# Two groups of expert tiles in one transfer: 512 KB loads and stores, two held each way

## The chip, the cores and the metric

The kernel runs on 1 core of one Trainium2 chip. The metric is the time of one execution on the device in microseconds (us); of several runs the median counts. The core has a matrix engine (PE, TensorE; its weight loads are listed as PEld), a vector engine (DVE), an activation engine (ACT), GpSimd (POOL) and a sync engine (SP). In this kernel SP issues all plain transfers, in the order in which they are written; POOL issues the indirect ones, which move rows to and from addresses that a table gives. All of them run on the core's 16 DMA engines.

## The reference

The input x is (4, 1024, 128) in float32, so there are 4096 tokens of width 128. Four residual blocks follow one another, each on a layernorm of x: a linear attention with a feed-forward part, a mixture of experts, a causal attention, and the same mixture of experts again. The change lies in the mixture, which is computed twice:

```python
logits = x @ router_w.T + expert_bias[None, :]          # 160 experts
top_w, top_idx = jax.lax.top_k(jax.nn.sigmoid(logits), 8)
top_w = top_w / (jnp.sum(top_w, -1, keepdims=True) + 1e-09) * 2.5
h1 = jax.nn.silu(jnp.einsum('th,eih->eti', x, w_gate))   # inner width 64
routed = jnp.einsum('eti,ehi->th', h1 * combine.T[:, :, None], w_down)
shared = jax.nn.silu(x @ w_gate_shared.T) @ w_down_shared.T
```

The kernel computes an expert for those tokens alone that chose it.

## The kernel before, in words

The stages run one after another, with a barrier between them; their names begin the names of their tiles. `a`, `f` and `m0_` to `m3_` are the first attention, its feed-forward part and the routing, batch by batch; `m` is the first pass through the experts; `b` and `B` are the causal attention of the two halves of the tokens; `n0`, `n1` the second routing and `n` the second pass through the experts.

**Slots.** Each half of the tokens (2048) has 16384 pairs of a token and a chosen expert. A tile is 64 slots of one expert. The first 160 tiles of a half belong to the experts in order; the rows that do not fit there go to 256 further tiles, whose experts the routing plans at run time (dynamic tiles). A group is 8 tiles, 512 rows, 256 KB; a half has 20 static and 32 dynamic groups. POOL scatters the normalised rows of 512 B to their slots in device memory (`Scatter`, L907, `slots_in`), one indirect transfer per tile of 128 tokens and choice. After the experts POOL gathers the results (`Gather.issue`, L931) from `slots_out` by the same table into a ring of four token tiles (`RING`), and DVE weighs and adds them to x (`Gather.add`, L951 to L956). POOL asks for the rows of a fifth token tile only when DVE has added the first.

**Experts** (`experts`, L1317 and on). For each half SP waits for its scatter, issues the loads of the first `DEEP` = 4 groups, and then in turn waits until PE has transposed a group's rows (`x_turned`) and loads the group four further on, waits until the group's result is in SBUF (`y_ready`) and stores it (L1344, L1349). So the load of group i + 5 stands on SP behind the store of group i. In a slot region partition p holds 4 consecutive rows of 128 floats: 2 KB in one piece.

PE's order is up(n), turn(n + 1), down(n - 1): eight multiplications with the gate weights (L1402), four transposes of the next group (L1389), eight multiplications with the down weights of the group before (L1413). ACT takes the transposed rows (L1434), applies silu (L1440) and takes the result (L1446). For dynamic groups DVE copies the eight experts' weights to one of `STAGED` = 4 buffers (L1471) once the dynamic group four earlier has gone down. In the second half of a stage DVE also adds a gathered token tile after the dynamic groups 8, 11, 14, ... 29, and the rest behind the last one.

`group_order` (L887) sets the order: 8 static groups first (`LEAD`), then three or two dynamic groups and one static one in turn, 52 in all.

POOL in a stage: it sends what is left of the second half's scatter, waits for it, then waits until all results of the first half are stored, and gathers that half's 16 token tiles (128 transfers); in `n` it also gathers the second half's behind them. In `m` the second half's are gathered during the stage `b`.

Of the kernel before, what the change touches and what calls it, by code (L numbers as in the profile page):

```python
# [9 lines left out]
ALU = mybir.AluOpType  # L10
# [3 lines left out]
P = 128  # L14
BATCH, SEQ, DM = 4, 1024, 128
# [26 lines left out]
EXPERTS, TOPK, INTER = 160, 8, 64  # L42
ROUTED_SCALE = 2.5
HALVES = 2
ROWS = 64
GROUP = 8
TURNS = GROUP * ROWS // P
TPH = TILES // HALVES
HALF_TOKENS = TPH * P
STATIC_GROUPS = EXPERTS // GROUP  # L50
DYN_TILES = HALF_TOKENS * TOPK // ROWS
OWNERS = DYN_TILES // P
DYN_GROUPS = DYN_TILES // GROUP
HALF_GROUPS = STATIC_GROUPS + DYN_GROUPS
GROUP_SLOTS = GROUP * ROWS
HALF_SLOTS = HALF_GROUPS * GROUP_SLOTS
LEAD = 8
CHUNKS = 4
CHUNK = EXPERTS // CHUNKS
# [2 lines left out]
SEND_A_STEP = (1, 2, 1, 1, 2, 1, 1, 2, 1, 1, 2, 1)  # L62
COMBINE_STEPS = (3, 7)
COMBINES = len(COMBINE_STEPS)
DEEP = 4
STAGED = 4
RING = 4
PICKED = 32768.0
LATER_SLOTS = float(ROWS * (EXPERTS - 1))
PER_EXPERT = 256.0  # L70
ZERO_FILLS = 13
assert HALF_SLOTS % (ZERO_FILLS * P) == 0 and HALF_GROUPS % DEEP == 0 and TPH * P * TOPK == DYN_TILES * ROWS and OWNERS == 2 and DYN_TILES == OWNERS * P
assert LEAD <= STATIC_GROUPS and CHUNK % GROUP == 0 and ROWS == INTER == P // 2 and TOPK * TPH % BPH == 0


# [810 lines left out]
def group_order():  # L886


    order, g = [(g, None) for g in range(LEAD)], LEAD
    for d in range(DYN_GROUPS):  # L890
        order.append((STATIC_GROUPS + d, d))
        if (g - LEAD + 1) * DYN_GROUPS <= (d + 1) * (STATIC_GROUPS - LEAD):
            order.append((g, None))
            g += 1
    return order


# [72 lines left out]
def route(nc, stage, G, W, h, first, tiles, xn, xn_free=None, send=None, loads=None):  # L970
# [9 lines left out]
    with Memory(nc, stage) as m:  # L980
# [25 lines left out]
        key_i, expert_i, slot_i, low = (m.sbuf(n, [P, TPB, TOPK], I32) for n in ("key_i", "expert_i", "slot_i", "low"))  # L1006
# [120 lines left out]
        def _(dve):  # L1127
# [102 lines left out]
            def find_places(w):  # L1230


                dve.wait_ge(ranked, w + 1)
                over, key = logits[:, w, :, :], probs[:, w, :, :]
                within = ps_lo[:].rearrange("p a (b e) -> p (a b) e", b=2)[:, :, 0:EXPERTS]
                early = G.old_delta if resumed else delta
                nc.vector.scalar_tensor_tensor(over, within, PICKED + ROWS, early[:].unsqueeze(1).to_broadcast([P, TPB, EXPERTS]),
                                               ALU.is_ge, ALU.mult)
                if resumed:
                    nc.vector.tensor_tensor(key, within, more[:].unsqueeze(1).to_broadcast([P, TPB, EXPERTS]), ALU.is_ge)  # L1240
                    nc.vector.drain()
# [12 lines left out]
                nc.vector.tensor_scalar(slot_i[:], key_i[:], 8, None, ALU.logical_shift_right)  # L1254
                nc.vector.tensor_scalar(expert_i[:], key_i[:], 255, None, ALU.bitwise_and)
                nc.vector.drain()
                nc.vector.tensor_scalar(low[:], slot_i[:], float(ROWS), LATER_SLOTS, ALU.is_ge, ALU.mult)
                nc.vector.tensor_scalar(to, expert_i[:], float(ROWS), None, ALU.mult)
                nc.vector.drain()
                nc.vector.tensor_tensor(to, to, low[:], ALU.max)  # L1260
                nc.vector.drain()
                nc.vector.tensor_tensor(slot_i[:], slot_i[:], to, ALU.add)
                nc.vector.drain()
                nc.vector.tensor_scalar(low[:], slot_i[:], P - 1, 2, ALU.bitwise_and, ALU.logical_shift_left)
                nc.vector.tensor_scalar(to, slot_i[:], 7, 3, ALU.logical_shift_right, ALU.bitwise_and)
                nc.vector.drain()
                nc.vector.tensor_scalar(slot_i[:], slot_i[:], ~(GROUP_SLOTS - 1), None, ALU.bitwise_and)
                nc.vector.tensor_tensor(to, to, low[:], ALU.bitwise_or)
                nc.vector.drain()
                nc.vector.tensor_tensor(to, to, slot_i[:], ALU.bitwise_or)  # L1270
# [45 lines left out]
def experts(nc, stage, G, S, scatter, out=None):  # L1316
# [1 line left out]


    with Memory(nc, stage) as m:  # L1320
        rows = m.sbuf("rows", [P, DEEP, TURNS, DM])
        xT = m.sbuf("xT", [P, 2, HALF])
        staged_w = m.sbuf("staged_w", [P, STAGED, GROUP, INTER + DM])
        hT = m.sbuf("hT", [P, 2, GROUP // 2, ROWS])
        y = m.sbuf("y", [P, DEEP, TURNS, DM])
        psX = m.psum("psX", [P, 2, HALF])
        psH = m.psum("psH", [P, 2, HALF])
        psY = m.psum("psY", [P, 2, 2, HALF])
        gather = Gather(nc, G, 0, m)
        flat = "p j d -> p (j d)"  # L1330
        src, dst = ([s.rearrange("(g p j) d -> g p (j d)", p=P, j=TURNS) for s in slots] for slots in (G.slots_in, G.slots_out))
        order = group_order()
        dynamic_at = [i for i, (_, d) in enumerate(order) if d is not None]
        rows_landed = [m.sem(f"rows_landed{i}") for i in range(DEEP)]
        stored = [m.sem(f"stored{i}") for i in range(DEEP)]
        x_turned, xT_ready, staged, up_done, hT_ready, down_done, y_ready, out_stored = (m.sem(n) for n in (
            "x_turned", "xT_ready", "staged", "up_done", "hT_ready", "down_done", "y_ready", "out_stored"))
        block = m.block()

        @block.sync  # L1340
        def _(sp):
            def load(h, i):
                n = h * HALF_GROUPS + i
                sp.dma_start(rows[:, n % DEEP, :, :].rearrange(flat), src[h][order[i][0]]).then_inc(rows_landed[n % DEEP], 16)  # L1344

            def store(h, i):
                n = h * HALF_GROUPS + i
                sp.wait_ge(y_ready, n + 1)
                sp.dma_start(dst[h][order[i][0]], y[:, n % DEEP, :, :].rearrange(flat)).then_inc(stored[n % DEEP], 16)  # L1349

            for h in range(HALVES):
                sp.wait_ge(S.scattered[h], 16 * TPH * TOPK)
                for i in range(DEEP):
                    load(h, i)
                for i in range(HALF_GROUPS):
                    if i + DEEP < HALF_GROUPS:
                        sp.wait_ge(x_turned, h * HALF_GROUPS + i + 1)
                        load(h, i + DEEP)
                    store(h, i)
            for s in stored:  # L1360
                sp.wait_ge(s, 16 * HALVES * HALF_GROUPS // DEEP)
            if out is not None:
                for b in range(BATCH):
                    sp.wait_ge(gather.added, TPB * (b + 1))
                    sp.dma_start(out[b].rearrange("(t p) d -> p t d", p=P), G.x[:, b, :, :]).then_inc(out_stored, 16)
                sp.wait_ge(out_stored, 16 * BATCH)

        @block.gpsimd
        def _(pool):
            scatter(TPH * TOPK - scatter.sent)  # L1370
            pool.wait_ge(S.scattered[1], 16 * TPH * TOPK)
            for h in range(HALVES if out is not None else 1):
                for s in stored:
                    pool.wait_ge(s, 16 * (h + 1) * HALF_GROUPS // DEEP)
                gather.issue(pool, TPH * TOPK)

        @block.tensor
        def _(pe):
# [3 lines left out]
                return slice(at, at + INTER)  # L1382

            def turn_rows(n):
                pe.wait_ge(rows_landed[n % DEEP], 16 * (n // DEEP + 1))
                if n >= 2:
                    pe.wait_ge(xT_ready, n - 1)
                for j in range(TURNS):
                    last = nc.tensor.transpose(psX[:, n % 2, j * P:(j + 1) * P], rows[:, n % DEEP, j, :], G.ident[:])  # L1389
                last.then_inc(x_turned, 1)  # L1390

            def up(n, g, d, ahead):
# [36 lines left out]
        def _(act):  # L1429
# [11 lines left out]

            def take_y(n):
                act.wait_ge(down_done, n + 1)
                if n >= DEEP:
                    act.wait_ge(stored[n % DEEP], 16 * (n // DEEP))
                nc.scalar.activation(y[:, n % DEEP, :, :].rearrange("p (q j) d -> p j q d", j=2),  # L1446
                                     psY[:, n % 2, :, 0:2 * DM].rearrange("p j (q d) -> p j q d", d=DM), ACT.Copy).then_inc(y_ready, 1)

            for h in range(HALVES):
# [658 lines left out]
```

## Time and profile before

| what | us |
|---|---|
| median of 3 runs | 2786.57 |
| lowest, highest run | 2781.81, 2813.83 |
| the profiled execution, as timed | 2792.29 |
| its span in the trace | 2790.2 |

Over the span PE is busy 68%, DVE 58%, ACT 38% and POOL 47%, and the DMA engines move 99 GB/s in the mean. These are shares of a program with many unlike stages; the change touches the two stages `m` (from about 977 to 1275 us) and `n` (from about 2276 us to the end), and what it is worth is read there, from what waits for what. Granted clock is the share of 2.4 GHz that TensorE was granted: 1.0 is 2.4 GHz, 0.5 is 1.2 GHz.

### The profile page before, as it was taken

The numbers are of one execution on the slowest core, as the hardware profiler recorded it, in microseconds if no ns is written. First come the engines' busy times: TensorE is split into PE (matmuls) and PEld (weight loads), VectorE is DVE, ScalarE is ACT, GpSimd is POOL, SyncE is SP. The second block draws the span as 40 slices with busy tenths as digits, with TensorE's granted clock in tenths as the row PEclk, the third lists the DMA queues.
The fourth block names the chain that finished last, engine by engine and source line by source line (L and its number), as shares of the span: only waits on it lengthen the run. The fifth ranks groups of instructions, "written<-read, shape, count | busy, mean of one in ns | idle before, by whom it ended". The sixth has DMA issues, their size and how long they took to land. (4 is left out here: it accounts for less than half of the span.)

```text
span 2790.2 us, 45283 instructions
## 1 busy us (share of the span) xinstructions
PE 1884.7 (68%) x15785; PEld 1088.3 (39%) x15785; DVE 1605.8 (58%) x4501; ACT 1073.3 (38%) x2010; POOL 1307.9 (47%) x1345
## 2 busy tenths in 40 slices
PE   5897597498498378852888886439988658477000
PEld 3455355256256256531333332214443336355000
DVE  5467557647647644564766663847676364237222
ACT  0153254144144066641255554114556426356000
POOL 0033165366366272772234343003556327777776
PEclk8998699699699589985677876557899769789555
DMA  9200000000003977862321100071121488478221
GB/s 378 102 1 2 12 22 12 27 26 12 26 27 68 192 251 241 268 199 95 70 56 41 40 24 23 4 174 49 48 64 33 85 185 273 159 239 259 58 60 53
DMA packets 140685, 276.18 MB, mean 99 GB/s; under 512 B 29766, under 2 KB 45382, under 8 KB 137126
## 3 DMA queue, kind: packets, MB, share of 16 engines
q1 hardware_dynamic: 107692, 206.12, 25.5%
q0 software_dynamic: 32768, 67.17, 8.2%
q8 instruction: 127, 2.08, 0.3%
q14 instruction: 98, 0.80, 0.1%
HBM read 146.77 MB, written 126.03 MB: 98 GB/s over the span
## 5 line engine op out<-in xcount | busy, mean ns | idle before, releaser
L907 POOL DMA_INDIRECT slots_in<-g_xs,g_place x384 | 383.2, 998 | 305.4 <-ACT B_pT L1898 102.4
L931 POOL DMA_INDIRECT g_xs<-slots_out,g_place x256 | 249.1, 973 | 201.9 <-ACT b_pT L1898 79.4
L931 POOL DMA_INDIRECT r_xs<-slots_out,g_place x256 | 251.8, 983 | 102.4 <-issue 66.7
L1920 DVE TENSOR_REDUCE B_peak<-B_psM 128x1 f32<-128x512 f32 (+3 forms) x384 | 189.6, 549 | 87.0 <-PE B_psM L1778 46.0
L1920 DVE TENSOR_REDUCE b_peak<-b_psM 128x1 f32<-128x512 f32 (+3 forms) x384 | 192.1, 550 | 82.5 <-PE b_psM L1778 52.7
L1898 ACT ACTIVATE b_pT<-b_psE 128x512 f32<-128x512 f32 (+3 forms) x384 | 164.4, 491 | 177.4 <-PE b_psE L1791 176.3
L1898 ACT ACTIVATE B_pT<-B_psE 128x512 f32<-128x512 f32 (+3 forms) x384 | 161.8, 495 | 153.8 <-PE B_psE L1791 152.3
L1471 DVE COPY n_staged_w<-wgd 128x192 f32 x512 | 106.8, 279 | 157.0 <-PE n_psY L1413 146.3
L907 POOL DMA_INDIRECT slots_in<-r_xs,g_place x128 | 125.1, 977 | 112.4 <-POOLq L93 70.9
L1471 DVE COPY m_staged_w<-wgd 128x192 f32 x512 | 105.1, 276 | 117.7 <-PE m_psY L1413 105.3
L1773 PE MATMUL b_psM<-b_kS,b_qS 72*128 72x384 bf16 (+3 forms) x320 | 121.3, 392 | 44.6 <-DMA b_kS<-k_parts 20.8
L1773 PE MATMUL B_psM<-B_kS,B_qS 72*128 72x384 bf16 (+3 forms) x320 | 113.5, 370 | 46.3 <-DMA B_kS<-k_parts 39.6
L1389 PE MATMUL n_psX<-g_ident,n_rows 128*128 128x128 f32 x416 | 75.1, 308 | 86.3 <-DMA n_rows<-slots_in 86.0
L1791 PE MATMUL b_psE<-b_qS,b_kS 75*128 75x512 bf16 (+3 forms) x384 | 123.5, 398 | 13.8 <-ACT b_pT L1898 11.3
L1434 ACT ACTIVATE n_xT<-n_psX 128x512 f32<-128x512 f32 x104 | 62.1, 598 | 137.6 <-PE n_psX L1389 137.4
L1791 PE MATMUL B_psE<-B_qS,B_kS 75*128 75x512 bf16 (+3 forms) x384 | 110.8, 362 | 4.8 <-ACT B_pT L1898 2.8
L1803 PE MATMUL b_psV<-b_pT,b_vb 128*32 128x512 f32 (+3 forms) x768 | 104.2, 622 | 10.7 <-POOL b_pT L1745 10.4
L1389 PE MATMUL m_psX<-g_ident,m_rows 128*128 128x128 f32 x416 | 72.6, 300 | 51.7 <-DMA m_rows<-slots_in 51.5
L1803 PE MATMUL B_psV<-B_pT,B_vb 128*32 128x512 f32 (+3 forms) x768 | 87.9, 531 | 17.0 <-POOL B_pT L1745 16.7
L467 PE MATMUL a__psA<-a_wk,a_xnT 128*128 128x512 f32 x128 | 67.7, 655 | 45.7 <-POOL a__v L428 45.7
L1434 ACT ACTIVATE m_xT<-m_psX 128x512 f32<-128x512 f32 x104 | 62.2, 598 | 93.2 <-PE m_psX L1389 93.0
L435 POOL TENSOR_TENSOR a__fold<-a__sq 128x512 f32<-128x512 f32 x32 | 41.8, 1305 | 107.3 <-ACT a__sq L606 107.3
(472 smaller groups left out, 4550.3 us busy)
## 6 DMA issues: line engine op xcount, KB each, us to landing
slots_in<-g_xs SPq DMA_DIRECT2D x26, 1024.0 KB
m_rows<-slots_in SPq DMA_DIRECT2D x104, 256.0 KB
slots_out<-m_y SPq DMA_DIRECT2D x104, 256.0 KB
n_rows<-slots_in SPq DMA_DIRECT2D x104, 256.0 KB
slots_out<-n_y SPq DMA_DIRECT2D x104, 256.0 KB
wgd<-in_w_downT SPq DMA_DIRECT2D x16, 1280.0 KB, 17.7
wgd<-in_w_gateT SPq DMA_DIRECT2D x8, 1280.0 KB, 15.8
slots_in<-g_xs,g_place POOLq DMA_INDIRECT x384, 2.2
```

Of the source, the lines that this page charges most:

```text
L435: nc.gpsimd.tensor_tensor(fold2[:, t % 2, :, :], squares[:, :, 0:DH // 2], squares[:, :, DH // 2:], ALU.add).then_inc(halved, 1)
L467: last = nc.tensor.matmul(psA[:, w, :], xT[:, t * P:(t + 1) * P], wk[:, w * HALF:(w + 1) * HALF], start=True, stop=True)
L907: self.nc.gpsimd.indirect_dma_start(self.G.slots_in[self.h], bass.IndirectOffsetOnAxis(self.G.place[:, TPH * self.h + t, k:k + 1], 0), sel ...
L931: self.nc.gpsimd.indirect_dma_start(self.rows(i)[:, k, :], None, self.G.slots_out[t // TPH], bass.IndirectOffsetOnAxis(self.G.place[:, t, ...
L1389: last = nc.tensor.transpose(psX[:, n % 2, j * P:(j + 1) * P], rows[:, n % DEEP, j, :], G.ident[:])
L1434: nc.scalar.activation(xT[:, n % 2, :], psX[:, n % 2, :], ACT.Copy).then_inc(xT_ready, 1)
L1471: last = nc.vector.tensor_copy(staged_w[:, d % STAGED, j, :], G.wgd[:].rearrange("p e i -> p (e i)")[:, bass.ds(e[j] * (INTER + DM), INTER ...
L1773: last = nc.tensor.matmul(psM[:, bank, 0:edge], qS[0:STACK, g, h, qt * P:(qt + 1) * P], kS[0:STACK, g, h, kh * HALF:kh * HALF + edge], sta ...
L1791: nc.tensor.matmul(psE[:, j % BANKS, q0:HALF], kS[0:STACK + 3, g, h, kt * P:(kt + 1) * P], qS[0:STACK + 3, g, h, half * HALF + q0:(half + ...
L1803: last = nc.tensor.matmul(psV[32 * h:32 * h + 32, half, q0:HALF], vb[:, kt, g * HG + h, :], pT[:, e % KEPT, h, q0:HALF], start=(kt == 0), ...
L1898: nc.scalar.activation(pT[:, e % KEPT, h, q0:HALF], psE[:, j % BANKS, q0:HALF], ACT.Exp, scale=SCALE).then_inc(e_taken, 1)
L1920: nc.vector.reduce_max(to, psM[:, bank, 0:size], AX.X).then_inc(m_taken, 1)
```

## The change

Two consecutive groups of the order become a pair, moved by one transfer of 512 KB. Rows and results of two pairs are held instead of four groups, so the SBUF they take is the same. In a slot region partition p now holds 8 consecutive rows, 4 KB in one piece; the table of places is computed with other constants in as many DVE instructions. SP waits for both groups of a pair, PE waits for a landing at the first group of a pair alone, and so does ACT for a store that frees its buffer. The order takes two dynamic groups and two static ones in turn, since a pair has to lie in one piece.

```diff
-GROUP_SLOTS = GROUP * ROWS
-HALF_SLOTS = HALF_GROUPS * GROUP_SLOTS
+PAIR = 2
+PAIR_SLOTS = PAIR * GROUP * ROWS
+HALF_PAIRS = HALF_GROUPS // PAIR
+HALF_SLOTS = HALF_PAIRS * PAIR_SLOTS
-DEEP = 4
+DEEP = 2
@@ group_order
-    for d in range(DYN_GROUPS):
-        order.append((STATIC_GROUPS + d, d))
-        if (g - LEAD + 1) * DYN_GROUPS <= (d + 1) * (STATIC_GROUPS - LEAD):
-            order.append((g, None))
-            g += 1
+    for d in range(0, DYN_GROUPS, PAIR):
+        order += [(STATIC_GROUPS + d + i, d + i) for i in range(PAIR)]
+        if (g - LEAD + PAIR) * DYN_GROUPS <= (d + PAIR) * (STATIC_GROUPS - LEAD):
+            order += [(g + i, None) for i in range(PAIR)]
+            g += PAIR
@@ find_places
-                nc.vector.tensor_scalar(low[:], slot_i[:], P - 1, 2, ALU.bitwise_and, ALU.logical_shift_left)
-                nc.vector.tensor_scalar(to, slot_i[:], 7, 3, ALU.logical_shift_right, ALU.bitwise_and)
+                nc.vector.tensor_scalar(low[:], slot_i[:], P - 1, 3, ALU.bitwise_and, ALU.logical_shift_left)
+                nc.vector.tensor_scalar(to, slot_i[:], 7, PAIR * TURNS - 1, ALU.logical_shift_right, ALU.bitwise_and)
@@ experts
-        rows = m.sbuf("rows", [P, DEEP, TURNS, DM])
+        rows = m.sbuf("rows", [P, DEEP, PAIR * TURNS, DM])
...
-                n = h * HALF_GROUPS + i
-                sp.wait_ge(y_ready, n + 1)
-                sp.dma_start(dst[h][order[i][0]], y[:, n % DEEP, :, :].rearrange(flat)).then_inc(stored[n % DEEP], 16)
+                n = h * HALF_PAIRS + i
+                sp.wait_ge(y_ready, PAIR * (n + 1))
+                sp.dma_start(dst[h][order[PAIR * i][0] // PAIR], y[:, n % DEEP, :, :].rearrange(flat)).then_inc(stored[n % DEEP], 16)
...
-                for i in range(HALF_GROUPS):
-                    if i + DEEP < HALF_GROUPS:
-                        sp.wait_ge(x_turned, h * HALF_GROUPS + i + 1)
+                for i in range(HALF_PAIRS):
+                    if i + DEEP < HALF_PAIRS:
+                        sp.wait_ge(x_turned, PAIR * (h * HALF_PAIRS + i + 1))
                         load(h, i + DEEP)
                     store(h, i)
...
-                pe.wait_ge(rows_landed[n % DEEP], 16 * (n // DEEP + 1))
+                pair, first = n // PAIR, TURNS * (n % PAIR)
+                if n % PAIR == 0:
+                    pe.wait_ge(rows_landed[pair % DEEP], 16 * (pair // DEEP + 1))
...
-                if n >= DEEP:
-                    act.wait_ge(stored[n % DEEP], 16 * (n // DEEP))
+                pair, first = n // PAIR, TURNS * (n % PAIR)
+                if n % PAIR == 0 and pair >= DEEP:
+                    act.wait_ge(stored[pair % DEEP], 16 * (pair // DEEP))
```

SP at the start of stage `m`, before (semaphores go by the name that their number had first: `a1_proj_landed` counts transposed groups, `a1_feats` results that are ready):

```order
L1344 DMA m_rows<-slots_in 128x512 [waits g_m_scattered0]
L1344 DMA m_rows<-slots_in 128x512 x3
L1344 DMA m_rows<-slots_in 128x512 [waits a1_proj_landed]
L1349 DMA slots_out<-m_y 128x512 [waits a1_feats]
L1344 DMA m_rows<-slots_in 128x512 [waits a1_proj_landed]
L1349 DMA slots_out<-m_y 128x512 [waits a1_feats]
```

SP at the same place, now (`a1_ident_made` counts transposed groups, `a1_folded` results; lines stand two further down):

```order
L1346 DMA m_rows<-slots_in 128x1024 [waits g_m_scattered0]
L1346 DMA m_rows<-slots_in 128x1024
L1346 DMA m_rows<-slots_in 128x1024 [waits a1_ident_made]
L1351 DMA slots_out<-m_y 128x1024 [waits a1_folded]
L1346 DMA m_rows<-slots_in 128x1024 [waits a1_ident_made]
L1351 DMA slots_out<-m_y 128x1024 [waits a1_folded]
```

A load of two groups still stands behind the store of the pair three earlier, and each wait is for the second group of a pair.

PE in stage `m`, third to fifth group, before (`a1_x_landed2`, `a1_x_landed3` and `a1_cleared` tell of landed rows, `a1_fold_done` of transposed rows in SBUF, `a1_x_turned` of silu's result):

```order
L1389 MATMUL m_psX<-g_ident,m_rows 128x128 [waits a1_fold_done,a1_x_landed3]
L1389 MATMUL m_psX<-g_ident,m_rows 128x128 x3
L1413 MATMUL m_psY<-wgd,m_hT 64x128 [waits a1_x_turned]
L1413 MATMUL m_psY<-wgd,m_hT 64x128 x7
L1402 MATMUL m_psH<-m_xT,wgd 64x64 [waits a1_x_turned,a1_fold_done]
L1402 MATMUL m_psH<-m_xT,wgd 64x64 x7
L1389 MATMUL m_psX<-g_ident,m_rows 128x128 [waits a1_fold_done,a1_cleared]
L1389 MATMUL m_psX<-g_ident,m_rows 128x128 x3
```

PE there, now (`a1_x_landed2` is the landing, `a1_zeros_made` transposed rows in SBUF, `a1_proj_landed` silu's result):

```order
L1393 MATMUL m_psX<-g_ident,m_rows 128x128 [waits a1_zeros_made,a1_x_landed2]
L1393 MATMUL m_psX<-g_ident,m_rows 128x128 x3
L1417 MATMUL m_psY<-wgd,m_hT 64x128 [waits a1_proj_landed]
L1417 MATMUL m_psY<-wgd,m_hT 64x128 x7
L1406 MATMUL m_psH<-m_xT,wgd 64x64 [waits a1_proj_landed,a1_zeros_made]
L1406 MATMUL m_psH<-m_xT,wgd 64x64 x7
L1393 MATMUL m_psX<-g_ident,m_rows 128x128 [waits a1_zeros_made]
L1393 MATMUL m_psX<-g_ident,m_rows 128x128 x3
```

The transposes of a pair's second group wait for no landing of their own any more; the multiplications between stand as they stood.

## Rows read from the trace of the kernel before

**Rows 1.** Engines by stretch: start:end, length, busy us (instructions) each, PEclk, DMA share, GB/s.
```profile
1000.00:1060.00 60.00, 50.15 (x936) 36.85 (x927) 28.31 (x134) 40.90 (x78) 45.23 (x47) 0.97 0.87 278
1062.00:1098.00 36.00, 32.96 (x632) 24.39 (x632) 17.66 (x98) 27.18 (x52) 0.00 (x0) 1.00 0.76 250
1112.00:1220.00 108.00, 86.00 (x1582) 63.51 (x1583) 67.29 (x248) 69.17 (x132) 79.91 (x81) 0.96 0.83 261
2300.00:2400.00 100.00, 82.71 (x1451) 60.96 (x1446) 46.97 (x224) 63.35 (x121) 76.24 (x78) 0.91 0.84 268
2460.00:2560.00 100.00, 84.01 (x1520) 61.54 (x1512) 65.55 (x246) 66.53 (x127) 73.42 (x75) 0.95 0.85 272
...
2420.00:2440.00 20.00, 0.00 (x0) 0.00 (x0) 0.00 (x0) 0.00 (x0) 13.22 (x14) 0.50 0.14 44
```

**Rows 2.** POOL in order of time: start us, us, instruction, [idle before, releaser].
```profile
1103.79 0.98 POOL L931 DMA_INDIRECT g_xs<-slots_out,g_place  x1 [44.55 <-DMA slots_out<-m_y]
...
1142.71 0.94 POOL L931 DMA_INDIRECT r_xs<-slots_out,g_place  x1 [0.31 <-issue]
1147.66 0.95 POOL L931 DMA_INDIRECT g_xs<-slots_out,g_place  x1 [4.00 <-DVE g_x L956]
...
1271.93 0.94 POOL L931 DMA_INDIRECT r_xs<-slots_out,g_place  x1 [0.30 <-issue]
...
2445.33 1.00 POOL L931 DMA_INDIRECT g_xs<-slots_out,g_place  x1 [1.52 <-DMA slots_in<-r_xs,g_place]
...
2489.85 0.96 POOL L931 DMA_INDIRECT g_xs<-slots_out,g_place  x1 [4.32 <-DVE g_x L956]
...
2779.06 0.96 POOL L931 DMA_INDIRECT r_xs<-slots_out,g_place  x1 [0.31 <-issue]
```

**Rows 3.** DVE in order of time, second half of `m`.
```profile
1184.17 1.72 DVE L1471 COPY m_staged_w<-wgd 128x192 f32 x8 [2.94 <-PE m_psY L1413]
...
1188.73 0.29 DVE L956 TENSOR_TENSOR g_x<-g_x,g_xs 128x128 f32<-128x128 f32 x1
```

**Rows 4.** Chain that ended last, in `n`: start us, us, what.
```profile
2445.09 2.48 DMA n_rows<-slots_in
...
2465.71 0.67 PE n_psX L1389 x4
...
2468.02 4.29 DMA n_rows<-slots_in
2472.35 0.66 PE n_psX L1389 x4
...
2474.72 4.69 DMA n_rows<-slots_in
2479.45 0.66 PE n_psX L1389 x4
```

**Rows 5.** PE and SP in order of time, an undisturbed cycle in `m`.
```profile
1003.04 0.66 PE L1389 MATMUL m_psX<-g_ident,m_rows 128*128 128x128 f32 x4
...
1005.00 0.65 PE L1389 MATMUL m_psX<-g_ident,m_rows 128*128 128x128 f32 x4
...
1006.94 0.32 SPq L1349 DMA_DIRECT2D slots_out<-m_y  x1
...
1007.30 0.46 SPq L1344 DMA_DIRECT2D m_rows<-slots_in  x1
```

**Rows 6.** PE in order of time, before the clock rose.
```profile
984.37 1.12 PE L1389 MATMUL m_psX<-g_ident,m_rows 128*128 128x128 f32 x4
...
987.22 1.12 PE L1389 MATMUL m_psX<-g_ident,m_rows 128*128 128x128 f32 x4
```

**Rows 7.** SP's DMA queue from 24 to 86 us: packets, MB, share of 16 engines' time.
```profile
DMA packets 3619, 26.38 MB, mean 425 GB/s; under 512 B 400, under 2 KB 400, under 8 KB 400
...
q1 hardware_dynamic: 3617, 26.36, 101.1%
```

**Rows 8.** The same from 1062 to 1098 us.
```profile
DMA packets 4896, 8.99 MB, mean 250 GB/s; under 512 B 547, under 2 KB 547, under 8 KB 4889
...
q1 hardware_dynamic: 4889, 8.89, 74.6%
```

More of the change, by code:

```diff
@@ L71 @@
 ZERO_FILLS = 13
-assert HALF_SLOTS % (ZERO_FILLS * P) == 0 and HALF_GROUPS % DEEP == 0 and TPH * P * TOPK == DYN_TILES * ROWS and OWNERS == 2 and DYN_TILES == OWNERS * P
+assert HALF_SLOTS % (ZERO_FILLS * P) == 0 and HALF_PAIRS % DEEP == 0 and DYN_GROUPS % PAIR == 0 and STATIC_GROUPS % PAIR == 0 and TPH * P * TOPK == DYN_TILES * ROWS and OWNERS == 2 and DYN_TILES == OWNERS * P
 assert LEAD <= STATIC_GROUPS and CHUNK % GROUP == 0 and ROWS == INTER == P // 2 and TOPK * TPH % BPH == 0
@@ L1263, in find_places @@
                 nc.vector.drain()
-                nc.vector.tensor_scalar(low[:], slot_i[:], P - 1, 2, ALU.bitwise_and, ALU.logical_shift_left)
-                nc.vector.tensor_scalar(to, slot_i[:], 7, 3, ALU.logical_shift_right, ALU.bitwise_and)
+                nc.vector.tensor_scalar(low[:], slot_i[:], P - 1, 3, ALU.bitwise_and, ALU.logical_shift_left)
+                nc.vector.tensor_scalar(to, slot_i[:], 7, PAIR * TURNS - 1, ALU.logical_shift_right, ALU.bitwise_and)
                 nc.vector.drain()
-                nc.vector.tensor_scalar(slot_i[:], slot_i[:], ~(GROUP_SLOTS - 1), None, ALU.bitwise_and)
+                nc.vector.tensor_scalar(slot_i[:], slot_i[:], ~(PAIR_SLOTS - 1), None, ALU.bitwise_and)
                 nc.vector.tensor_tensor(to, to, low[:], ALU.bitwise_or)
@@ L1324, in experts @@
         hT = m.sbuf("hT", [P, 2, GROUP // 2, ROWS])
-        y = m.sbuf("y", [P, DEEP, TURNS, DM])
+        y = m.sbuf("y", [P, DEEP, PAIR * TURNS, DM])
         psX = m.psum("psX", [P, 2, HALF])
@@ L1330, in experts @@
         flat = "p j d -> p (j d)"
-        src, dst = ([s.rearrange("(g p j) d -> g p (j d)", p=P, j=TURNS) for s in slots] for slots in (G.slots_in, G.slots_out))
+        src, dst = ([s.rearrange("(g p j) d -> g p (j d)", p=P, j=PAIR * TURNS) for s in slots] for slots in (G.slots_in, G.slots_out))
         order = group_order()
@@ L1342, in load @@
             def load(h, i):
-                n = h * HALF_GROUPS + i
-                sp.dma_start(rows[:, n % DEEP, :, :].rearrange(flat), src[h][order[i][0]]).then_inc(rows_landed[n % DEEP], 16)
+                n = h * HALF_PAIRS + i
+                sp.dma_start(rows[:, n % DEEP, :, :].rearrange(flat), src[h][order[PAIR * i][0] // PAIR]).then_inc(rows_landed[n % DEEP], 16)
             def store(h, i):
-                n = h * HALF_GROUPS + i
-                sp.wait_ge(y_ready, n + 1)
-                sp.dma_start(dst[h][order[i][0]], y[:, n % DEEP, :, :].rearrange(flat)).then_inc(stored[n % DEEP], 16)
+                n = h * HALF_PAIRS + i
+                sp.wait_ge(y_ready, PAIR * (n + 1))
+                sp.dma_start(dst[h][order[PAIR * i][0] // PAIR], y[:, n % DEEP, :, :].rearrange(flat)).then_inc(stored[n % DEEP], 16)
             for h in range(HALVES):
@@ L1360, in _ @@
             for s in stored:
-                sp.wait_ge(s, 16 * HALVES * HALF_GROUPS // DEEP)
+                sp.wait_ge(s, 16 * HALVES * HALF_PAIRS // DEEP)
             if out is not None:
@@ L1373, in _ @@
                 for s in stored:
-                    pool.wait_ge(s, 16 * (h + 1) * HALF_GROUPS // DEEP)
+                    pool.wait_ge(s, 16 * (h + 1) * HALF_PAIRS // DEEP)
                 gather.issue(pool, TPH * TOPK)
@@ L1388, in turn_rows @@
                 for j in range(TURNS):
-                    last = nc.tensor.transpose(psX[:, n % 2, j * P:(j + 1) * P], rows[:, n % DEEP, j, :], G.ident[:])
+                    last = nc.tensor.transpose(psX[:, n % 2, j * P:(j + 1) * P], rows[:, pair % DEEP, first + j, :], G.ident[:])
                 last.then_inc(x_turned, 1)
@@ L1443, in take_y @@
                 act.wait_ge(down_done, n + 1)
-                if n >= DEEP:
-                    act.wait_ge(stored[n % DEEP], 16 * (n // DEEP))
-                nc.scalar.activation(y[:, n % DEEP, :, :].rearrange("p (q j) d -> p j q d", j=2),
+                pair, first = n // PAIR, TURNS * (n % PAIR)
+                if n % PAIR == 0 and pair >= DEEP:
+                    act.wait_ge(stored[pair % DEEP], 16 * (pair // DEEP))
+                nc.scalar.activation(y[:, pair % DEEP, first:first + TURNS, :].rearrange("p (q j) d -> p j q d", j=2),
                                      psY[:, n % 2, :, 0:2 * DM].rearrange("p j (q d) -> p j q d", d=DM), ACT.Copy).then_inc(y_ready, 1)
```

## The prediction

> **What bounds the kernel now.** I first looked for the time in the two expert stages that sets their ends, then for what sets the pace inside them.
>
> POOL in order of time [rows 2] shows the ends. In `m` POOL stands idle for 44.55 us until the last store of the first half has landed, then gathers from 1103.79 to 1271.93 us, and with that the stage is over. In `n` it begins at 2445.33, as soon as the second half's scatter has landed, and gathers without a longer pause until 2779.06, at the end of the program. So three things count: how long the first half of `m` takes, and in `m` and `n` whether the gathers are held up while the second half runs. They are held up once: after 4 token tiles POOL waits 4.00 and 4.32 us for DVE's first addition, since the ring is full. Otherwise POOL runs, but with little to spare: a token tile costs it 8 x 1.26 = 10.1 us, so the fifth addition is due about 40.4 us after 1147.66, at 1188.1, and it ends at 1188.73 + 0.29 = 1189.0 [rows 2, 3]. DVE comes to it behind a copy that waited 2.94 us for PE. What slows PE in the second halves therefore reaches POOL. The first half of `n` does not count: its engines stand still from 2420 to 2440 us [rows 1] while POOL scatters.
>
> The pace inside is in the table by stretches [rows 1]. ACT has three instructions a group, so 78 in 60 us are 26 groups: 2.31 us each while POOL scatters; 2.08 with POOL idle; 2.45, 2.48 and 2.36 in the other stretches. An undisturbed cycle takes 1.96 us (1003.04 to 1005.00, [rows 5]). The rest is waiting for rows: the chain of waits in `n` goes from a transpose at 2465.71 to a load's issue at 2468.02, over 4.29 us of DMA to the transpose at 2472.35, three groups on; the next turn of this loop has 4.69 us of DMA and ends at 2479.45 [rows 4]. They take 6.64 and 7.10 us for 3 groups, 2.21 and 2.37 each, 2.29 in the mean. The engine's part of the loop is 2.31 and 2.37 us, the same as from 1005.00 to 1007.30 [rows 5]. So a load may take 3 x 1.96 - 2.30 = 3.58 us before PE waits, and takes 4.49 in the mean. The loop is of waiting, not of bytes: a load with nothing ahead of it takes 2.48 us [rows 4].
>
> **The change part by part.** *The loop.* The load of pair p + 2 is issued behind the store of pair p - 1, which needs the result of group 2p - 1. That is one cycle later after the pair's first transpose than now: 2.34 + 1.96 = 4.30 us. In return a turn serves 4 groups. A load may take 4 x 1.96 - 4.30 = 3.54 us, as much as now; beyond that every microsecond is shared by 4 groups instead of 3. But the transfer is twice as long, and a group cannot begin before all of it has landed.
>
> *The price of a transfer.* No transfer of this stage has 4 KB pieces. Zeros were written in 8 KB pieces: 101.1% of 16 engines over 62 us are 1003 us, for 3617 - 400 = 3217 pieces 312 ns each [rows 7]. In the stretch without POOL 74.6% over 36 us are 430 us for 4889 - 547 = 4342 pieces of 2 KB, 99 ns each [rows 8]. On the line between, 4 KB take 170 ns (an estimate from these two); an engine moves 8 pieces of a transfer, so one of 512 KB keeps it 0.57 us longer. Bounds of a pair's load, from issue to transpose: from below, 2.48 alone, 0.57 for its own length and 8 x 0.170 for the store ahead less the 0.36 us between their issues (1006.94 to 1007.30, [rows 5]), which is 4.05; from above, today's 4.49 and 2 x 8 x 0.099 if a 4 KB piece costs as much as two and store and load both count, which is 6.07. Nearest is today's load under the same scatters and gathers. I add its own 0.57 alone, since at this pace fewer transfers are queued: 5.06, which is also the middle of the ends. The loop is then (4.30 + 5.06) / 4 = 2.34 us a group against 2.29, **0.05 more**; the ends give 2.09 and 2.59, 0.20 less and 0.30 more.
>
> Pieces of 2 KB cost 48 ns a KB and pieces of 8 KB 39 [rows 7, 8], a fifth at most. The Trainium skill (Perfetto Trace Analysis, DMA Optimizations) puts more on this: putting small transfers together, 2 KB to 4 or 8 KB, can raise throughput very much. By that rule the pair's load would come near its lower bound, and the sum would be that of the first rival.
>
> *First half of `m`.* The first 8 groups run on rows loaded ahead, or while PE's cycle is 2.85 us (984.37 to 987.22, [rows 6]), which covers the loop; 44 x 0.05 = 2.2 us. The first load and the last store are longer by 0.57 each: 1.1. Together **3.3**.
>
> *Second halves of `m` and `n`.* The first load stands behind the last store: 1.1. The latest addition is the fifth: it stands behind the copy for dynamic group 20, whose buffer is free once dynamic group 16 has gone down, the 31st of the order before and now alike. 30 x 0.05 = 1.5. **2.6** in each stage, if all of it reaches POOL. The first addition needs the 13th group instead of the 14th, which takes back a cycle where POOL waits. Its pauses, less the 0.30 us that each of its instructions has ahead [rows 2], bound any gain here to 3.7 and 4.0 us.
>
> *At nothing.* 26 loads and 26 stores fewer a half on SP, 0.32 to 0.46 us each [rows 5]: SP waits most of the time, and without that cover it would only gain. Four or six dynamic groups in a row instead of three: a copy takes 1.72 us [rows 3] against a cycle of 1.96 or more, and an addition fits into the two static groups; without this cover PE would wait about 2 us in each run of six. ACT waits for a store when it comes to a pair's buffer again: three cycles after the store's issue less its own 0.6 us, at 2.34 a group 6.4 us, more than a load's 5.06; a store that took longer would hold ACT by the excess. The scattered rows of an expert lie 4 KB apart instead of 2: the bound is that POOL's own pace of 1.26 us stands, as it waits for no landing.
>
> The **sum** is 3.3 + 2.6 + 2.6 = 8.5 us. The profiled execution took 2792.3 (its span and 2.1 us around it), so 2800.8; it lies 5.7 above the median of the runs, so I say **2795**.
>
> **The rivals.** *Larger pieces pay.* At 4.05 us for a pair's load the loop is 2.09: 44 x 0.20 less in the first half of `m`, 8.8, plus 1.1, and POOL's pauses of 3.7 and 4.0 gone: 15.4 less, 2771. For it: DMA is 0.83 to 0.87 busy [rows 1], so a fifth less would empty the queues. Against it: with POOL idle it is 0.76 and PE waits little.
>
> *The transfer counts in full.* At 6.07 the loop is 2.59: 13.2 + 1.1, and twice 9.0 + 1.1, 34.5 more: 2821. It speaks for it that the store stands directly ahead on the same queue.
>
> *PE's clock falls* (the other side). PE now waits in one piece at every pair. At 1.2 GHz its own cycle is 2.85 us [rows 6], longer than the loop, so the clock decides as soon as it stays there. It costs 44 x (2.85 - 2.22) = 28 us in the first half of `m` (2.22 is the mean of 26 groups at 2.31 and 18 at 2.08), 30 x (2.85 - 2.45) = 12 and 30 x (2.85 - 2.36) = 15 in the second halves, and 3.3 at their ends: 58 more, 2845. For it: the stretch at 2.48 us a group has a granted clock of 0.91, the one at 2.08 has 1.00 [rows 1]. Against it: 0.91 is still 2.4 GHz for most of it, at a longer cycle than I forecast.
>
> *The pieces do not grow,* if a row of 4 KB were moved as two of 2: that is the second rival's price.
>
> **How the numbers follow.** The forecast's own case (a load of 4.7 to 5.6 us; 2.25 to 2.48 a group, about 1 less to 23 more; 2786 to 2810) has 0.56; larger pieces pay 0.22; the transfer in full, or pieces that do not grow, 0.13; the clock 0.09. The range is 2770 to 2832: it takes in both bounds of the load and leaves out most of the clock's case and either tail. A change of 2%, 56 us, is about what a measurement of this kernel can tell from none, as its three runs lie 32 us apart. Slower by over 2% is reached by most of the clock's case alone, 0.06; faster by over 2% by none of them, as all that could go is 44 x (2.22 - 1.96) = 11 us in the first half of `m` and the two pauses, 0.02; within 2%, 0.92.
>
> **What would show it.** Transposes that wait for rows only at every second group, with 4.7 to 5.6 us from a load's issue to its transpose; four groups a turn in 9.4 us; the first gather of `m` some 3 us later after the stage's start; POOL's pauses in the second halves at the first and the fifth addition. It is wrong if the granted clock in these stretches falls below 0.9, if ACT waits for a store, or if PE waits for DVE's copies.

## The result and the profile after

In 28 runs of each the median went from 2794.96 to 2812.34 us, 17.4 more. The ratio over all runs is 1.0079 with a 95% interval of 1.0059 to 1.0099, some 22 us. The change costs 0.8%: less than 2%, but not nothing. The profiled execution took 2808.59 us (span 2806.4) against 2792.29: 16.3 more, where 8.5 had been forecast. The runs of one kernel lie up to 36 us apart, and each trace is one execution: what follows divides the difference of two executions, and a piece of it can be chance.

The engines by stretch after the change (columns as in [rows 1]):

```profile
1000.00:1060.00 60.00, 49.95 (x904) 36.73 (x900) 28.09 (x136) 39.33 (x75) 43.26 (x45) 0.94 0.79 269
1062.00:1098.00 36.00, 30.79 (x565) 22.69 (x565) 16.19 (x91) 24.46 (x47) 0.00 (x0) 0.95 0.66 231
1112.00:1220.00 108.00, 87.45 (x1578) 64.55 (x1576) 62.07 (x236) 68.58 (x131) 79.25 (x81) 0.94 0.77 255
2300.00:2400.00 100.00, 79.74 (x1448) 58.77 (x1444) 43.85 (x207) 63.06 (x121) 76.03 (x78) 0.95 0.80 263
2460.00:2560.00 100.00, 79.10 (x1387) 58.62 (x1388) 53.04 (x206) 60.55 (x116) 66.62 (x68) 0.92 0.73 241
```

A third of ACT's instructions are the groups again: 2.40, 2.30, 2.47, 2.48 and 2.59 us each, where [rows 1] give 2.31, 2.08, 2.45, 2.48 and 2.36. Three stretches lost, and in each the DMA engines are less busy than before (0.79 for 0.87, 0.66 for 0.76, 0.73 for 0.85). The kernel did not run out of bytes; it asks for them later.

POOL in order of time after the change (start us, us, instruction, [idle before, releaser]), with all its pauses while it gathers:

```profile
1108.54 0.99 POOL L933 DMA_INDIRECT g_xs<-slots_out,g_place  x1 [51.85 <-DMA slots_out<-m_y]
1152.98 0.94 POOL L933 DMA_INDIRECT g_xs<-slots_out,g_place  x1 [4.67 <-DVE g_x L958]
...
1278.62 0.94 POOL L933 DMA_INDIRECT r_xs<-slots_out,g_place  x1 [0.30 <-issue]
2452.64 1.00 POOL L933 DMA_INDIRECT g_xs<-slots_out,g_place  x1 [1.53 <-DMA slots_in<-r_xs,g_place]
...
2500.30 0.95 POOL L933 DMA_INDIRECT g_xs<-slots_out,g_place  x1 [7.55 <-DVE g_x L958]
...
2512.00 0.95 POOL L933 DMA_INDIRECT g_xs<-slots_out,g_place  x1 [1.44 <-DVE g_x L958]
...
2547.26 0.95 POOL L933 DMA_INDIRECT g_xs<-slots_out,g_place  x1 [4.48 <-DVE g_x L958]
...
2795.42 0.95 POOL L933 DMA_INDIRECT r_xs<-slots_out,g_place  x1 [0.30 <-issue]
```

With [rows 2] this divides the 16.2 us by which the span grew:

| piece of the span | before | after | difference | forecast |
|---|---|---|---|---|
| start to the first load of `m` | 977.6 | 975.2 | -2.4 | 0 |
| first load to first gather of `m` | 126.2 | 133.3 | +7.2 | 3.3 |
| first to last gather of `m` | 168.1 | 170.1 | +1.9 | 2.6 |
| on to the first load of `n` | 1004.6 | 1005.7 | +1.1 | 0 |
| first load to first gather of `n` | 168.8 | 168.3 | -0.5 | 0 |
| gathers of `n` | 333.7 | 342.8 | +9.1 | 2.6 |
| the rest | 11.1 | 11.0 | -0.2 | 0 |

The first, fourth, fifth and last rows together are -2.0. The loss is 18.2 us in the other three. Of the 9.1 in `n` 8.6 are POOL's pauses: less 0.30 each they were 4.0 and are 7.25 + 1.14 + 4.18 = 12.6. How far such a piece can be trusted, two traces of one kernel show: the slots and the order with the transfers of before (below) have 341.8 us of gathers in `n` in one, nearly as much as here, and 334.3 in the other.

The chain that ended last, in the second half of `n` (start us, us, what):

```profile
2467.34 5.35 DMA n_rows<-slots_in
...
2472.74 1.11 PE n_psX L1393 x4
...
2483.94 0.67 PE n_psX L1393 x4
...
2488.21 5.77 DMA n_rows<-slots_in
...
2494.02 0.67 PE n_psX L1393 x4
...
2498.29 5.20 DMA n_rows<-slots_in
...
2503.53 0.67 PE n_psX L1393 x4
...
2527.23 7.28 DMA n_rows<-slots_in
...
2534.55 1.11 PE n_psX L1393 x4
```

This is the loop of the prediction, now over four groups: from 2483.94 to the load at 2488.21 are 4.27 us of engines, then 5.77 of DMA; the turns from 2483.94 to 2494.02 and on to 2503.53 take 10.08 and 9.51 us, 2.52 and 2.38 a group. In [rows 4] a turn took 6.64 and 7.10 for three. Behind two of these loads, of 5.35 and 7.28 us, four transposes take 1.11 us, as at 1.2 GHz [rows 6], and behind those of 5.77 and 5.20 us 0.67.

Read out of every turn (one way round the loop) from the seventh group of a half on, a load from its issue to its first transpose takes, in the four halves in order (`m` first and second, `n` first and second), 4.35, 4.96, 4.89, 4.77 us before and 5.02, 5.33, 5.46, 5.79 after. The loop makes of it (2.30 + load)/3 before and (4.30 + load)/4 after. That is 2.22, 2.42, 2.40, 2.36 us a group before and 2.33, 2.41, 2.44, 2.52 after. Behind the first 8 groups the trace has 2.23, 2.42, 2.47, 2.40 and 2.37, 2.40, 2.47, 2.53: the sum closes within 0.07 in both kernels. By itself this proves little, as a load that has landed early is counted until its transpose: it closes also where PE sets the pace, as in the kernel with its loads ahead (below), (0.7 + 7.16) / 4 = 1.97 for 1.96. It shows that the engines' part stayed what it was. That the loads are what is waited for, and what that costs, the experiments have to show.

### The profile page after: what moved, and what is told of

It is laid out like the page before. It is cut to its first block and busy times, and to the rows that moved or that the text cites. A ratio compares the mean times of both kernels' runs of the same rounds, so it can differ in the third digit from the quotient of the medians.

```text
span 2806.4 us, 44868 instructions
## 1 busy us (share of the span) xinstructions
PE 1885.1 (67%) x15785; PEld 1092.5 (39%) x15785; DVE 1608.3 (57%) x4501; ACT 1072.7 (38%) x2010; POOL 1307.7 (47%) x1345
## 3 DMA queue, kind: packets, MB, share of 16 engines
q8 instruction: 127, 2.08, 0.3%
```

## The experiments

**The theories.** A: the loop. Of it, A1 is that a pair's load stands on SP behind a store that waits for the second group's result, and A2 that the first group must wait until all 512 KB have landed. B: the new order delays DVE's additions and so POOL. C: slots with 4 KB between an expert's rows, or pieces of 4 KB, cost by themselves. Ratios are to the kernel before, run in turn with it on the same chip; the after kernel stands at 1.0079. Of each edit the deciding lines are shown.

### Parts of the change by themselves

**The order alone,** put into the kernel before. Its rule gives six or four dynamic groups and then two static ones, not two of each in turn:

```diff
+    for d in range(0, DYN_GROUPS, 2):
+        order += [(STATIC_GROUPS + d + i, d + i) for i in range(2)]
+        if (g - LEAD + 2) * DYN_GROUPS <= (d + 2) * (STATIC_GROUPS - LEAD):
+            order += [(g + i, None) for i in range(2)]
+            g += 2
```

> The kernel before with the new order alone (two dynamic, two static groups in turn); transfers of 256 KB, four held, as before. Theory A (a pair cannot begin before all of its 512 KB have landed, so the loop from a load to the load behind it is longer): no difference from before, within 4 us; in m 126 us from the first load's issue to POOL's first gather, and 335 us of gathers in n. Theory B (the order: more dynamic groups in a row keep DVE's copies and additions late, and POOL with them): the 9 us that the change lost in n's gathers (334.7 to 343.7 us) appear here, total 8 to 12 us more. Theory C (rows of an expert 4 KB apart, or pieces of 4 KB, move more slowly): no difference.

Measured: 0.9985 (0.9952 to 1.0017); the gathers of `n` take 332.8 us for 333.7. B falls as the cause of the 9 us. In `m` POOL pauses here at the seventh and eighth token tile too, and its gathers take 171.5 us for 168.1, in this one trace.

**The slots and the order, with the transfers of before:** regions of pairs, but each group loaded and stored by 256 KB in pieces of 2 KB, four held each way.

```diff
+                part = slice(TURNS * DM * (g % PAIR), TURNS * DM * (g % PAIR + 1))
+                sp.dma_start(rows[:, n % 4, :, :].rearrange(flat), src[h][g // PAIR][:, part]).then_inc(rows_landed[n % 4], 16)
...
+                sp.dma_start(dst[h][g // PAIR][:, part], y[:, n % 4, :, :].rearrange(flat)).then_inc(stored[n % 4], 16)
```

> The changed kernel with its order and its slots (8 rows a partition, rows of an expert 4 KB apart), but transfers of one group, 256 KB in 2 KB pieces, four held each way. Theory A: as the order alone, near the kernel before, 126 us in the first half of m. Theory B: as the order alone, 8 to 12 us more than before. Theory C, if it is the distance between rows: slower than before by 15 to 22 us, as the changed kernel; if it is the piece: no difference.

Measured: 1.0034 (1.0003 to 1.0064). Since that was more than A allows, the same kernel was run once more on another chip:

> The slots and the order of the change with transfers of 256 KB, as in the earlier run of it, which came out 0.34% over before with an interval from 0.03 to 0.64. If slots whose rows lie 4 KB apart cost: again 0.2 to 0.6% over. Theory A: within 0.2% of before.

Measured: 1.0051 (1.0017 to 1.0085). So the slots cost 0.3 to 0.5% when they are moved group by group. In the first half of `m` a load takes 4.45 and 4.66 us in the two traces, for 4.35 before, and in the second halves 5.0 to 5.4 for 4.8 to 5.0; in the first half of `n` it takes less, 4.67 and 4.46 for 4.89. Why is open: a part of C stands. The two traces of this one kernel lie 0.06 to 0.17 us a group apart, half by half.

**SP alone by pairs,** in the kernel before: two loads and two stores of 256 KB each, behind the events of the second group.

```diff
+                for i in range(0, HALF_GROUPS, 2):
                     if i + DEEP < HALF_GROUPS:
+                        sp.wait_ge(x_turned, h * HALF_GROUPS + i + 2)
                         load(h, i + DEEP)
+                        load(h, i + 1 + DEEP)
+                    sp.wait_ge(y_ready, h * HALF_GROUPS + i + 2)
                     store(h, i)
+                    store(h, i + 1)
```

> The kernel before with its own order, slots and transfers of 256 KB, four held each way; SP alone works by pairs: it waits for the second group of a pair to be transposed, issues two loads of 256 KB, waits for the second group's result, and issues two stores. Theory A1 (what costs is that a pair's load stands on SP behind the result of the second group of an earlier pair): as the changed kernel, 0.5 to 0.9% over before, a loop of (4.30 + 5.06) / 4 = 2.34 us a group or more. Theory A2 (what costs is the landing: the first group of a pair waits for 512 KB): half of that or less, as the first load lands by itself, some 0.6 us earlier. Theory C (the distance of 4 KB between rows, or the larger pieces): as before, within 0.3%.

Measured: 1.0022 (0.9992 to 1.0052). Inconclusive: the interval holds 1. The first half of `m` takes 130.7 us for 126.2, which points to a price of A1, smaller than expected; it is one trace against one, and the two of the kernel above have 129.0 and 131.1.

**Only the loads by pairs:** the after kernel, with the results stored group by group.

```diff
+                sp.wait_ge(y_ready, n + 1)
+                sp.dma_start(dst[h][g // PAIR][:, part], y[:, n % 4, :, :].rearrange(flat)).then_inc(stored[n % 4], 16)
...
-                    store(h, i)
+                    store(h, PAIR * i)
+                    store(h, PAIR * i + 1)
```

> The changed kernel with its stores in two transfers of 256 KB (2 KB pieces), each when its group's result is ready, four held; loads of 512 KB as in the change. Theory A2: the load still lands as a whole, but the store directly ahead is half as long: issue to transpose 0.3 to 0.6 us less than the changed kernel's 5.0 to 5.8, some 0.1 us a group, 0.3 to 0.6% over before. Theory A1: as the changed kernel, 0.8%. Theory C: 0.3% over before, what the slots alone cost.

Measured: 1.0050 (1.0019 to 1.0082), which cannot be told from the after kernel, nor does it part the theories: all three prices lie in the interval.

**Only the stores by pairs:** the after kernel with loads of 256 KB, each with its own wait, four held.

```diff
+                for i in range(HALF_GROUPS):
+                    if i + 4 < HALF_GROUPS:
+                        sp.wait_ge(x_turned, h * HALF_GROUPS + i + 1)
+                        load(h, i + 4)
+                    if i % PAIR:
+                        store(h, i // PAIR)
```

> The changed kernel with its loads in two transfers of 256 KB, each with a wait of its own, four held; stores of 512 KB as in the change. Theory A2: a group begins when its own 256 KB have landed: issue to transpose 0.6 us less than in the changed kernel, 0.15 us a group, 0.2 to 0.5% over before. Theory A1: half the loads still stand behind the result of a pair's second group: 0.6 to 0.9%. Theory C: 0.3% over before.

Measured: 0.9971 (0.9944 to 0.9999). All three theories had it above 1, and it is not. So long stores cost nothing that shows, nor do the slots here; the loss came with the loads. Half of the loads have no store directly ahead of them here, so it is less bound than the kernel before too.

**SP by pairs, but two landings:** the after kernel with each load as two of 256 KB, back to back, and a wait of its own for each.

```diff
+                    if i + 2 < HALF_PAIRS:
                         sp.wait_ge(x_turned, PAIR * (h * HALF_PAIRS + i + 1))
-                        load(h, i + DEEP)
+                        load(h, PAIR * (i + 2))
+                        load(h, PAIR * (i + 2) + 1)
                     store(h, i)
```

> The changed kernel, SP working by pairs and stores of 512 KB as in it, but each load of 512 KB made as two of 256 KB, issued back to back, each with a wait of its own. Theory A2 (the first group of a pair waits for all 512 KB): the first group's rows come some 0.6 us earlier, 0.15 us a group: 0.2 to 0.5% over before, 0.3 to 0.6% under the changed kernel, and the pauses of POOL in n together some 4 to 8 us instead of 13.5. Theory A1 (a pair's load stands behind the result of a pair's second group, however it lands): as the changed kernel, 0.6 to 0.9% over before.

Measured: 1.0034 (1.0010 to 1.0058). It stands between: from 0.9971 to here only SP's order differs (0.6%, A1), from here to 1.0079 only the loads' size, pieces and landing (0.45%, A2). The intervals do not meet, though barely, and the three kernels ran in three sets, each against the kernel before. POOL's pauses in `n`, less 0.30 each, are 6.0 us together here, where A2 had 4 to 8.

### Pieces of 2 KB in transfers of 512 KB

The two groups of a pair lie apart in SBUF, so each transfer has 256 pieces of 2 KB instead of 128 of 4 KB; all waits are those of the after kernel.

```diff
-        rows = m.sbuf("rows", [P, DEEP, PAIR * TURNS, DM])
+        rows = m.sbuf("rows", [P, PAIR, DEEP, TURNS, DM])
-        y = m.sbuf("y", [P, DEEP, PAIR * TURNS, DM])
+        y = m.sbuf("y", [P, PAIR, DEEP, TURNS, DM])
```

> The changed kernel with the two groups of a pair apart in SBUF, so that each transfer of 512 KB is made of 256 pieces of 2 KB instead of 128 of 4 KB; all else the same. Theory A (either form): a transfer takes an engine 16 x 99 ns instead of 8 x 170, 0.2 us more, and with the store ahead 0.4: 0.1 us a group more than the changed kernel, 0.9 to 1.2% over before. Theory C, the larger piece being what costs: 0.3 to 0.5% over before. If the rule that 2 KB pieces are much slower than 4 KB ones held, over 1.5%.

Measured: 1.0125 (1.0088 to 1.0162); loads take 5.68 to 6.31 us, 0.5 to 0.7 more than after in each half. What a piece costs the DMA engines is read as in [rows 8], from 1062 to 1098 us (packets, MB, share of 16 engines' time); first the after kernel:

```profile
DMA packets 2255, 8.32 MB, mean 231 GB/s; under 512 B 240, under 2 KB 240, under 8 KB 2248
...
q1 hardware_dynamic: 2248, 8.23, 64.9%
```

and this one:

```profile
DMA packets 4057, 7.89 MB, mean 219 GB/s; under 512 B 240, under 2 KB 240, under 8 KB 4051
...
q1 hardware_dynamic: 4051, 7.81, 63.5%
```

64.9% of 16 engines over 36 us are 374 us for 2248 - 240 = 2008 pieces of 4 KB, 186 ns each. Here it is 366 us for 3811 of 2 KB, 96 each, 192 for two. So 4 KB pieces save the engines 3%, not what the two kernels differ by. The issue differs more. SP's transfers in `m`, after (duration in ns, min/median/max):

```profile
L1346 SPq DMA_DIRECT2D m_rows<-slots_in x52: 319/432/1435, 975.2 to 1227.4; - x52
L1351 SPq DMA_DIRECT2D slots_out<-m_y x52: 319/320/323, 989.9 to 1238.8; - x52
```

and in this kernel:

```profile
L1346 SPq DMA_DIRECT2D m_rows<-slots_in x52: 517/622/1667, 976.2 to 1254.6; - x52
L1351 SPq DMA_DIRECT2D slots_out<-m_y x52: 513/554/566, 990.8 to 1267.7; - x52
```

The store's 0.23 us more stand in the loop ahead of the load's issue, and the load's own 0.19 are part of the 0.5 to 0.7; the other 0.3 to 0.5 are not accounted for. Between whole kernels the longer pieces are worth 0.46% (1.0125 against 1.0079, intervals that overlap). The Trainium skill (Perfetto Trace Analysis, DMA Optimizations) says that putting small transfers together, from 2 KB to 4 or 8 KB, can raise throughput dramatically, and calls it the primary optimization when HBM utilization is high but the kernel is bound by DMA; these runs show the sign of it, and 3% of the engines' time.

### Slack for the loop

**The kernel before with its loads two places further ahead on SP:** each waits only until its buffer is free, and stands ahead of the store of group i.

```diff
+                for i in range(-2, HALF_GROUPS):
+                    if i + 2 + DEEP < HALF_GROUPS:
+                        sp.wait_ge(x_turned, h * HALF_GROUPS + i + 3)
+                        load(h, i + 2 + DEEP)
+                    if i >= 0:
+                        store(h, i)
```

> The kernel before, with each load written two places further ahead on SP, so that it waits for its buffer alone and stands ahead of the store that it stood behind; no other edit. Theory A: a load may now take 4 x 1.96 - 0.7 = 7.1 us before PE waits; the first half of m comes near 1.96 to 2.05 us a group, 9 to 12 us less than before, and POOL's pauses of 4 us in the second halves shrink by 2 to 4 each; total 12 to 20 us less. Theory B: nothing in the second halves, as DVE sets them; 9 to 12 less from m alone. Theory C and any other by which the DMA engines' bytes set the pace (0.8 busy): within 4 us of before.

Measured: 0.9918 (0.9884 to 0.9952), the fastest of all by this ratio, and some 23 us where theory A had 12 to 20. Its first stretch by engine:

```profile
1000.00:1060.00 60.00, 57.26 (x1102) 42.51 (x1100) 37.87 (x176) 48.40 (x92) 43.23 (x45) 1.00 0.95 326
```

1.96 us a group, the undisturbed cycle of [rows 5], with the DMA engines 0.95 busy at 326 GB/s. POOL in order of time, its first gather in `m` and its only pause in the second half of `n`:

```profile
1088.96 0.99 POOL L931 DMA_INDIRECT g_xs<-slots_out,g_place  x1 [32.14 <-DMA slots_out<-m_y]
...
2477.71 0.95 POOL L931 DMA_INDIRECT g_xs<-slots_out,g_place  x1 [1.46 <-DVE g_x L956]
```

The first half of `m` takes 113.5 us for 126.2, and the pause is 1.46 for 4.32. The waits for rows on PE in `m` (us, times) fall to the two starts of a half, in this kernel

```profile
  PE m_psX L1390: 22.4, 2
```

against, in the kernel before and the after kernel,

```profile
  PE m_psX L1389: 51.5, 27
...
  PE m_psX L1393: 55.9, 34
```

**The after kernel with its loads one pair further ahead,** by the same edit (`range(-1, HALF_PAIRS)`, `load(h, i + 1 + DEEP)` ahead of `store(h, i)`):

> The changed kernel with each load written one pair further ahead on SP, ahead of the store of the pair before. Theory A: the loop becomes 1.96 + 0.7 + 5.4 us for four groups, 2.0 a group; the first half of m falls from 133 us to 115 to 120, POOL's pauses in n go; total 20 to 30 us less than the changed kernel, 0 to 10 below the kernel before. Theory B: the 9 us in n's gathers stay, only m gains. Theory C: within 5 us of the changed kernel.

Measured: 0.9933 (0.9905 to 0.9962), some 19 us under the kernel before where theory A had 0 to 10. The whole of the loss is gone, with 512 KB transfers, the new slots and the new order in place.

**The after kernel with three pairs of rows held,** SP's order unchanged; results are stored group by group, three held, so that SBUF suffices.

```diff
-DEEP = 2
+DEEP = 3
...
-        y = m.sbuf("y", [P, DEEP, PAIR * TURNS, DM])
+        y = m.sbuf("y", [P, 3, TURNS, DM])
```

> The changed kernel with three pairs of rows held instead of two, and, to make room, results stored group by group, three held; loads of 512 KB behind the same stores. Theory A (either form: the loop from one load to the load behind it): the loop is 6 groups long, (4.3 + 5 to 6) / 6 is under PE's own 1.96 us, so PE no longer waits for rows; 1.96 to 2.1 us a group in the first half of m, 0.4 to 0.8% under the kernel before, as with the loads issued ahead. If the length of the transfer or the larger pieces cost by themselves: no better than the loads alone paired, 0.5% over.

Measured: 0.9940 (0.9913 to 0.9967). Its first stretch:

```profile
1000.00:1060.00 60.00, 56.13 (x1082) 41.74 (x1080) 36.41 (x168) 45.66 (x90) 44.64 (x47) 1.00 0.95 320
```

2.00 us a group: a loop over six groups has room for the same loads. So slack from the order and slack from buffers do the same, and once it is there it shows neither the size of the transfers nor the slots: the three kernels' intervals overlap throughout. In the traces the groups of `m`'s second half still differ, 2.09 us each with the loads of before ahead, 2.24 and 2.17 in the two kernels with pairs; but POOL ends the stage, and its pauses there are 1.47 us or less.

## Why the prediction was right, and where it was not

The mechanism came: the time is within 2%, the loop over four groups decides, the loss comes through the three pieces named, and the median lies in the range. The size did not: the loss was forecast at half or less (8.5, against 16.2 in the traces, 18.2 in those pieces, and some 22 over all runs), and 2812.34 lies above the 2810 at which its own case ended. Of the 17 by which it is over 2795, 8.4 come from the base: the three runs of before had a median of 2786.57, 28 have 2794.96. The range was wide enough for either bound of the load's price, so that it held says little for the sum. And with 28 runs each the interval is 0.2% to either side, not the 2% that three runs let expect.

- **The engine's part of the loop,** 4.30 forecast, is 4.27 in the chain. Right.
- **The base of the first half of `m` was the failing step.** "2.34 us a group against 2.29, 0.05 more" set the new loop against the two turns of `n` in [rows 4], with loads of 4.29 and 4.69. In `m` a load took 4.35 and a group 2.23; the prediction itself used 2.22 there, for the clock rival. Its own 2.34 less 2.22 are 0.12, 44 x 0.12 + 1.1 = 6.4. Measured are 2.37 less 2.23, 44 x 0.14 = 6.2, and 1.0 at the ends: 7.2, where 3.3 was forecast. The price of the load was right there: 5.06 forecast, 5.02 measured.
- **The load in the second halves was mis-sized:** 5.33 and 5.79 for 5.06. A 4 KB piece costs 186 ns, not the 170 of the line between 2 and 8 KB, but 8 x 16 ns are only 0.13 of it. The rest is open; it is not a matter of single long loads like the 7.28 us above, as the medians are 5.46 and 5.65. (The prediction's 48 ns a KB for pieces of 2 KB is 99 / 2 = 49.5; nothing else hangs on it.)
- **The first 8 groups were not free.** In the second half of `n` they went from 2.51 to 2.79 us each, 2.2 us: there the fourth load, the first that stands behind a store, is already waited for, 5.35 us at 2467.34, and behind it four transposes took 1.11 us, the time that they take at 1.2 GHz [rows 6].
- **The fifth addition** held POOL in `n`, for 4.48 us, the first for 7.55, and the second, which was not forecast, for 1.44; that an earlier group takes back a cycle at the first was not seen there (with the order alone that pause is 2.92 for 4.32). In `m` the fifth held nothing. There the +1.9 is 0.67 at the first addition and, with no pause, 1.4 us in POOL's own pace from 1152.98 to 1278.62; why that pace is longer is open. From the second half's first load, which stands behind the first half's last store, to its first transposes `m` took 4.70 us for 2.76, 1.9 more where 1.1 was the term.
- **At nothing:** ACT waited for no store, PE for DVE's copies 1.5 us in all of `m` and 0.7 in `n`, and the order alone cost nothing that a ratio shows. The slots were put at nothing as far as POOL's own pace goes; their loads cost 0.3 to 0.5% when moved group by group, a term that the prediction lacked. Whether it is part of the after kernel's loss is not shown: the one trace with as long gathers in `n` says it may be, the 0.9971 with the same slots that it need not.
- **What was to be seen:** waits at every second group came, by bunches; 4.7 to 5.6 us for a load held in three halves of four; 9.4 us for four groups was 9.5 to 10.1, half by half; the first gather of `m` came 7.2 us later after the stage's start, not 3.
- **The rivals.** Larger pieces did not pay: 3% of the engines' time and a shorter issue against two groups' landing. The transfer did not count in full: no half reaches 6.07. The pieces did grow: the 8.23 MB above went in 2248 packets. The clock did not fall below 0.92 in the stretches of before. Its mechanism shows only locally: the granted clock was 0.51 from 2534.50 to 2541.00 us, after PE had stood idle for 2.71. But the kernel before has as much of it: behind the first four groups of each half, 11 groups of `m` and `n` together have four transposes of over 1 us there, and 10 after the change. With its loads ahead the kernel before has none.

What the experiments add is the cause behind the loop: the engines could carry the bytes, but the request comes late, behind a store that waits for a result (A1), and must land whole before a group can begin (A2). With the load ahead of the store the same engines carry 326 GB/s and PE waits for rows only at the starts of the halves (and 6.3 us in `m` for DVE's copies). Putting the loads ahead in the kernel before gives 0.9918, better than both kernels compared here.

## What to carry to other kernels

Where an engine waits for loads, divide the loop before changing the transfer: engine time from buffer free to the load's issue, time of the load, groups a turn serves; a load that stands on an in-order queue behind a store pays for that store's wait. Move the request first, since that took no buffer and was worth more than any size of transfer here. And take the base of a difference from the very stretch that it is applied to.

## What the runs showed of the hardware

- SP's issue grows with the pieces: 0.32 us for a store of 128 pieces, of 2 KB before as of 4 KB after, 0.55 for 256 of 2 KB. A load right behind a store took 0.43, and 0.32 (the median in `m`) where the loads stand ahead.
- A piece of 2 KB takes 96 to 99 ns, one of 4 KB 186, of an engine's time while POOL is idle: nearly in proportion.
- A share of 0.87 of the DMA engines' time was no limit: with the loads asked for earlier it was 0.95, and 326 GB/s for 278, while PE kept its undisturbed cycle.
